# One-hot comparisons of a graph network kernel on Trainium2, issued as seven VectorE instructions a block instead of three

### Which function is being tuned?

```python
msg_in = jnp.concatenate([x[src], edge_attr], axis=-1)      # 400000 x (128 + 64)
h = relu(msg_in @ W1.T + b1)
agg = segment_sum(h @ W2.T + b2, dst)                        # 12500 x 128
x = layernorm(x + gru(agg, x))                               # first layer
agg = segment_sum(x[dst], src);  mean = agg / max(degree, 1)
x = layernorm(x + mean @ weight + x @ root_weight + bias)    # second layer
```

### What was edited?

`rows` issues two comparisons of five groups (490 elements in each partition) where it issued one of ten (980). `cols` issues comparisons of two groups (512 elements): three of them where there was one of 1536 elements, two where there was one of 1024. What is computed, what is waited for and the place in the order stay as they are; `hot_ready` is told of by the last instruction of a half.

```diff
             def rows(s):
                 dve.wait_ge(twin_ready, s.times(1, 1))
                 reach(dve, a_done, s.times(PAIRS, -PAIRS))
-                V.tensor_tensor(row1[s.c % 2][:].rearrange("p g (a b) -> p g a b", b=2), paired(RW, GB),
-                                twin_of(s, 0, 0, GB, RW), ALU.is_equal)
+                for lo in range(0, GB, GB // 2):
+                    V.tensor_tensor(row1[s.c % 2][:, lo:lo + GB // 2].rearrange("p g (a b) -> p g a b", b=2), paired(RW, GB // 2),
+                                    twin_of(s, 0, lo, lo + GB // 2, RW), ALU.is_equal)
 
             def cols(s, half):
-                lo, hi = ((0, 6), (6, GB))[half]
-                V.tensor_tensor(col1[s.c % 2][:, lo:hi, :].rearrange("p g (a b) -> p g a b", b=2), paired(LOS, hi - lo),
-                                twin_of(s, 1, lo, hi, LOS), ALU.is_equal).then_inc(hot_ready, 1)
+                for lo in range(*((0, 6), (6, GB))[half], 2):
+                    last = V.tensor_tensor(col1[s.c % 2][:, lo:lo + 2, :].rearrange("p g (a b) -> p g a b", b=2), paired(LOS, 2),
+                                           twin_of(s, 1, lo, lo + 2, LOS), ALU.is_equal)
+                last.then_inc(hot_ready, 1)
```

### Where does the old version spend its time?

One profiled execution on the slowest core, in us unless ns is written; L12 is line 12 of the kernel. 1 busy time (PEld: TensorE's weight loads), 2 busy tenths in 40 slices (PEclk: granted clock), 3 DMA queues, 4 the chain that ended last, 5 costly groups with the idle time before them and its releaser, 6 DMA issues.

```text
span 4571.9 us, 90420 instructions
## 1 busy us (share of the span) xinstructions
PE 3986.8 (87%) x30332; PEld 3531.8 (77%) x30332; DVE 3296.7 (72%) x9964; ACT 2362.2 (52%) x4278; POOL 3254.6 (71%) x3198
## 2 busy tenths in 40 slices
PE   6477999888989898988898898989898999989875
PEld 6376788787879787877788787879787888878764
DVE  4454778686868686877778776868687777878655
ACT  2155555555555555555555555555555555555533
POOL 1677777777777777777777777777777777777700
PEclk8577898998989898999899998989898989989889
DMA  7454879696969697977879796969697887969655
GB/s 217 86 166 149 231 221 252 193 268 192 268 175 288 184 265 203 249 219 221 231 222 254 208 267 177 287 176 278 194 256 214 237 239 212 260 197 267 179 166 171
DMA packets 1017768, 998.76 MB, mean 218 GB/s; under 512 B 204167, under 2 KB 857548, under 8 KB 1016921
## 3 DMA queue, kind: packets, MB, share of 16 engines
q1 hardware_dynamic: 830878, 459.88, 39.3%
q10 hardware_dynamic: 84075, 321.56, 20.9%
q0 software_dynamic: 102352, 211.43, 17.5%
HBM read 655.22 MB, written 337.22 MB: 217 GB/s over the span
## 4 chain that ended last, share of the span: by engine, by line
PE 34%; POOL 29%; issue 15%; DVE 8%; DMA 7%; ACT 2%; SPq 0%; DVEq 0%; POOLq 0%; ACTq 0%
POOL ring L834 23%; PE stream_pse L1204 7%; PE stream_psw L1228 7%; PE stream_psa L1213 6%; PE stream_pse L1196 6%; POOL stream_yg L834 6%; PE stream_psw_third L1228 4%; DMA ring<-in_ea_blocks_dram 3%; DMA ring<-y,ring 3%; DVE stream_col L974 2%; PE stream_psw L1264 1%; ACT stream_a_sb L889 1%; DMA stream_yg<-y,ring 1%; ACT stream_hid L851 1%; DVE stream_xb L1021 1%
## 5 line engine op out<-in xcount | busy, mean ns | idle before, releaser
L834 POOL DMA_INDIRECT ring<-y,ring x2480 | 2541.2, 1025 | 759.5 <-issue 728.1
L889 ACT CAST stream_a_sb<-stream_psa 98x512 f16<-98x512 f32 x3125 | 1767.5, 585 | 1535.0 <-PE stream_psa L1213 1452.7
L1213 PE MATMUL stream_psa<-stream_col,stream_row 128*98 128x256 f16 x6250 | 1174.2, 291 | 152.9 <-ACT stream_a_sb L889 118.3
L1204 PE MATMUL stream_pse<-w1b,ring 128*128 128x128 f32 x6250 | 1054.8, 304 | 104.8 <-DVE ring L952 34.3
L974 DVE TENSOR_TENSOR stream_col<-iota_lo,stream_twin 128x1536 f16<-128x1536 f16 x1250 | 1020.9, 817 | 0.0
L1204 PEld LDWEIGHTS stream_pse<-w1b,ring 128*128 128x128 f32 x6250 | 897.9, 211 | 158.8 <-issue 65.4
L952 DVE TENSOR_TENSOR ring<-stream_pse,ring 128x384 f32<-128x384 f32 x1000 | 486.9, 487 | 695.9 <-PE stream_pse L1204 416.8
L1213 PEld LDWEIGHTS stream_psa<-stream_col,stream_row 128*98 128x98 f16 x6250 | 768.3, 133 | 236.5 <-ACT stream_a_sb L889 121.4
L1228 PE MATMUL stream_psw<-stream_z,stream_strip 128*128 128x257 f16 x5850 | 848.4, 275 | 23.4 <-DVE stream_sums L988 22.8
L1196 PEld LDWEIGHTS stream_pse<-stream_seg,stream_hid 128*128 128x128 f32 x6250 | 809.9, 205 | 0.8
L1196 PE MATMUL stream_pse<-stream_seg,stream_hid 128*128 128x32 f32 x6250 | 808.1, 279 | 0.0
(11 more groups left out here) (206 smaller groups left out, 2395.9 us busy)
## 6 DMA issues: line engine op xcount, KB each, us to landing
A<-stream_a_sb ACTq DMA_DIRECT2D x625, 490.0 KB
stream_strip<-A SPq DMA_DIRECT2D x1862, 160.0 KB
ring<-in_ea_blocks_dram SPq DMA_DIRECT2D x625, 160.0 KB
ring<-y,ring POOLq DMA_INDIRECT x2500
stream_yg<-y,ring POOLq DMA_INDIRECT x625
stream_col<-A SPq DMA_DIRECT2D x84, 96.0 KB, 2.5
prologue_xt<-in_xT_dram SPq DMA_DIRECT2D x14, 448.0 KB, 4.6
y<-prologue_ysb SPq DMA_DIRECT2D x14, 448.0 KB, 3.1
```

Source lines behind the costliest of these rows:

```text
L834: nc.gpsimd.indirect_dma_start(out=yg[s.c % YR][:, t, :], out_offset=None, in_=h.y, in_offset=bass.IndirectOffsetOnAxis(ap=idx[s.c // (PH ...
L889: nc.scalar.copy(a_sb[s.c % AR][0:RW, j, :], psa[BANK[j]][0:RW, :]).then_inc(a_out, 1)
L1204: last = nc.tensor.matmul(pse[half][:, (t - lo) * D:(t - lo + 1) * D], ea[s.c % 2][:, t * P:(t + 1) * P], h.w1b[:], start=True, stop=True)
L1213: last = nc.tensor.matmul(psa[BANK[j]][0:RW, e * LOS:(e + 1) * LOS], row1[s.c % 2][:, 2 * j + e, :], col1[s.c % 2][:, 2 * j + e, :], start ...
```

### What were the times without the change?

| | |
|---|---|
| median of 3 runs | 4579.04 us (4568.23 to 4592.81) |
| the profiled execution | 4573.65 us |
| its span | 4571.9 us |
| PE busy | 3986.8 us, 87% |
| DVE busy | 3296.7 us, 72% |
| POOL busy | 3254.6 us, 71% |
| ACT busy | 2362.2 us, 52% |

### Faster or slower?

Run time went down by 1.5%.

The changed kernel takes 4507.95 us (median of 4 runs, 4504.44 to 4511.12) against 4573.64 us for the kernel before on the same chip: a ratio of 0.985, 95% interval 0.982 to 0.989, so 66 us faster. The forecast was 4497, 77 us under the profiled execution of the kernel before.

The account below looks back on a forecast made before the run. POOL, working without a stop on its gather launches, was taken to set the stream's length, with PE the bound in dense blocks. 4573.65 - 96 (shorter holds) + 18 (DVE) = 4496 us, put down as 4497; 8-in-10 range 4432 to 4590.

Parts of the forecast that it names:

- Step 1: POOL's gather launches: shorter DVE comparisons hold them for less time, freeing 137 us of POOL's time.
- its own sign: POOL's longest launch on line 834 should fall from 1748 to about 1210 ns; staying at 1.7 us refutes shorter holds.
- the formula: Holds of a block's five launches: 5 x (sum of squared streaming times) / (2 x 6.61); 275 us before, 95 left after scaling.
- a launch that arrives at a random moment: POOL's launches: an instruction streaming for s holds one with chance s / 6.61, for s/2 on average.
- Step 2: From POOL to the kernel's time: of 137 us freed, the middle value of 96 us comes out.
- The lower end: Least passing on: only POOL launches on the chain count, 1245 of 3105, 40%, so 55 us.
- all of it passes: Rival: POOL is the only bound, so all 137 us come out; 4437 us, 4455 with DVE's 18 us; chance 17%.
- Step 3: DVE: four more instructions a block take 167 us of its time, of which 18 us come out.
- Step 4: Columns for PE: `hot_ready` comes 0.20 us (half 0) and 0.27 us (both) later; cost within DVE's 18 us.
- The sum: Whole kernel: 4573.65 - 96 + 18 = 4496 us against the profiled execution, put down as 4497.

Follow-up runs that it names:

- pool_slower: The changed kernel with a POOL memset of 400 elements behind the five launches of each block; 4691.88 us, ratio 1.023 to 1.028.
- fill3: The kernel before with its three comparisons a block replaced by three memsets meant to last as long; 4503.05 us, ratio 0.980 to 0.985.
- pads4: The kernel before plus four one-element DVE copies a block, behind the rows and each half of the columns; 4540.60 us, ratio 0.990 to 0.993.
- pads_end: The kernel before plus four one-element DVE copies a block, all behind the second half of the columns; 4616.39 us, ratio 1.006 to 1.011.
- after_pads: The changed kernel plus four one-element DVE copies a block, behind the rows and each half of the columns; 4517.13 us, ratio 0.985 to 0.989.
- after_pool: The changed kernel with a POOL memset of one element behind the five launches of each block; 4504.73 us, ratio 0.982 to 0.986.
- fill7: The changed kernel with its seven comparisons a block replaced by seven memsets about as long; 4586.08 us, ratio 1.000 to 1.003.

### Why was the prediction right, and where it was not?

**What bounds the kernel: right**, and more so than the prediction used. POOL runs without a stop before and after, and *pool_slower* confirms it for the changed kernel.

**Step 1, the holds: right in kind, wrong in size.** By its own sign (a maximum that stays at 1.7 us) this step fails: it rose to 2.1. Comparisons hold launches (*fill3*), they took 418 and 408 ns as forecast, and the holds went down. But by 73 us, not 137. Two premises failed.

The first is that a launch "goes on when that one instruction is through". It was read from the earlier trace rows, and it is so for every held launch of the trace before. In the changed kernel 72 launches are held over two pieces or more, and what they lose beyond their first piece is 48 us. The holds of one piece come to 109 us there, where the formula left 95, and DVE's other instructions have 21 us, where 20 were set down. So of the 64 us by which the forecast of the holds missed (115 against 179), 48 are this premise.

The second is "a launch that arrives at a random moment". It gave 275 us for the kernel before, close to the measured 252, by luck: *pads4* and *pads_end*, with the same lengths, have 214 and 297. In the trace before fewer launches meet a streaming comparison than at random (603, where the share of time in which one streams would give 857), but each loses more (0.38 us on average, where half of a comparison that is met at random would be 0.32). Launches follow each other in 1.25 us and DVE repeats its order in every phase, so the same meetings tend to recur: in the trace before, the holds in DVE's block k = 25 were 0.62 us on average over the 18 phases, in *pads4* 0.15. They recur only in part, since the holds of a whole phase still go from 9.1 to 16.5 us. That the one-piece holds of the changed kernel lie within 14 us of the formula is no proof of it either.

**Step 2, passing on: wrong.** I let 96 of 137 us come out, 0.70, between 40% by POOL's share of the chain and all of it. Measured are 66 of 73 us, and for added POOL time 184 of 182. POOL's waits for PE and ACT rose from 54.5 to 101.2 us as forecast, but nearly all of that are its own pauses, so this sign says nothing. The lower end, launches on the chain, was not a bound at all. The rival "all of it passes" was the right one in this step; its time failed with step 1.

**Step 3, DVE's instructions: 18 us were set down, and none is seen as such.** *pads4* and *pads_end* add four instructions and leave the remainder at 3880; the changed kernel's is 3884. What four instructions do is to move the meetings: the holds by -38 or +45 us, the time by -39 or +38. DVE's busy time rose by 168 us, not 390, since it counts overlaps once; 390 in the last part of the prediction was a slip, 167 in step 3 was right. PE's waits for sums of units fell from 36 us to 6 (lines 988 and 990) where I had feared a rise.

**Step 4**: PE's waits for columns are 28.5 us as before (28.8), so the later `hot_ready` cost nothing.

**The sum**, -96 + 18 = -78 (put down as 4497, so -77), against -66: close because a size too large by 64 us met a share too small. The number should not be trusted as evidence for the steps.

**What stays open.** How much of the 66 us belongs to the shorter pieces and how much to other moments? Three kernels with long comparisons have holds of 214, 252 and 297 us; four with the pieces of the changed kernel (changed, *after_pads*, *after_pool*, *pool_slower*) have 174 to 192. The groups don't overlap and their means differ by 73 us, so the length counts. But a single such pair may differ by 23 us or by 122, and each of the seven is one trace. Why of two launches that both start 0.09 us behind a piece one is held over three pieces and the other over one was not settled.

**A hold for the whole instruction.** The Trainium skill's page "SBUF — State Buffer", section "Who interferes with whom", speaks of an exclusive lock for a whole instruction and infers that descriptor generation isn't touched by a tensor_tensor. *fill3* decides: with memsets in place of comparisons the mean falls from 1025 to 957 ns, so the inference does not hold for these launches. The first part agrees for most of them, and not for the 1.82 us at 948.31.

### What carries over to other kernels?

An engine that is 71% busy can set the pace: add its sequencer's pauses to its busy time and see whether they fill the stretch, and then test it by adding work to it, since the chain of waits can name another engine. Where two engines meet at a shared resource in a fixed rhythm, an average over random moments gives the kind of effect and not its size; try two or three cuts and placements and compare the sum of holds, here from 151 to 297 us. And before crediting a change of a per cent, add the same number of useless instructions to the kernel before: here that alone gave 39 us.

### What the hardware did that I had not expected

- A launch can be held over three adjacent comparisons (1.82 us, where one piece allows 1.21), and the next time, at the same 0.09 us behind the first piece, over one (1.15 us).
- A launch that starts during a sum with one operand in PSUM takes its usual time: 595 such launches of the trace before, none held by more than 21 ns.
- POOL's memset of one element between launches costs nothing, since it fits into the pause of 0.305 us; one of 400 elements costs 0.30 us of its 0.45.
- A DVE memset starts after the end of the instruction ahead of it, and later the longer it is itself: by 0.17 us with 1067 elements, 0.11 with 751, 0.10 with 723, 0.04 with 431 or 419 (*fill3*, *fill7*). A comparison starts 0.08 us before its neighbour's end.
